# A convolution and a patch-spectrum layer: pairs of images on the partition halves, or one image as two bands

### What is the reference?

```python
# layer 0: 3x3 convolution, weights sign(w) * alpha
x = x + conv3x3(_gn(x), sign(weight) * alpha)
# layer 1, on v = _gn(x)
h = einsum('oc,bchw->bohw', w_in, v)                 # 64 -> 256 channels
f = rfft2(patches_8x8(h)) * fft_filt                 # per channel and frequency
h = unpatch(irfft2(f))
h = depthwise_conv3x3(h, w_dw)                       # 256 channels, 'SAME'
x1, x2 = split(h, 2, axis=1)
x = x + einsum('oc,bchw->bohw', w_out, gelu(x1) * x2)

def _gn(v, G=32, eps=1e-5):
    g = v.reshape(B, G, C // G, H, W)
    m, s = mean(g, axis=(2, 3, 4)), var(g, axis=(2, 3, 4))
    return (g - m) / sqrt(s + eps)
```

### What was edited?

The host now lays each image out as two bands of 56 rows on the partition halves, the lower band upside down, so that the seam is the last row of both. An image has 7 strips, and four images follow one another. The head does 7 strips of image 0 and 4 of image 1; 3 more come in step 1, and steps 4 to 17 have one each. At the seam the convolution reads the other band's last row with extra matmuls, and in the last strip of each image the row beyond the seam is copied by ScalarE (`crossing`) and added by VectorE to the other band (`across`). The taps of the lower band are mirrored. The group sums join the two bands with one matmul of three signed columns. In the head the folds go through four buffers that borrow the room of `v_hi` and `v_lo`; images 1 to 3 are loaded strip by strip. Each image has its own statistics in layer 0 and layer 1.

```diff
-    B, _, H, W = x.shape
-    PAIRS = B // 2
-    STRIPS = H // ROWS
+def build(nc, x, conv_w, alpha, w_in, w_dw, filt, w_out, forward, pick, group, signs, identity, nodes, taps, ext, out):
+    IMAGES, _, pixels = x.shape
+    H = W = math.isqrt(BANDS * pixels)
+    BAND = H // BANDS
+    STRIPS = BAND // ROWS
+    TOTAL = IMAGES * STRIPS
...
+    HALF_BUFS = 2
+    HEAD_BUFS = 4
...
-    CHUNKS = [(s0, s0 + 2) for s0 in range(0, STRIPS - 2, 2)] + [(STRIPS - 2, STRIPS - 1), (STRIPS - 1, STRIPS)]
-    LATE_FROM = SLOTS - STRIPS
-    LATE_STEP = STRIPS - LATE_FROM + OUT + 1
-
-
+    CHUNKS = [[(0, 2), (2, 4), (4, 6), (6, 7)] if n == 0 else [(s, s + 1) for s in range(STRIPS)] for n in range(IMAGES)]
+
+
+    EARLY = 4
     FILL_STEP = 1
-    FILL = (5, 6, 7)
-    EARLY = FILL[-1] + 1
-    CONV_FROM, CONV_TO = 10, 12
-    NORM_STEPS = {CONV_FROM - 2: (EARLY + 1,), CONV_FROM - 1: (EARLY + 2,), CONV_FROM: (EARLY + 3, EARLY + 4), CONV_FROM + 1: (EARLY + 5,)}
-
-
-    FIRST_X1 = 6
-    GROUPX1_AFTER = 9
-    assert EARLY + 2 * (CONV_TO + 1 - CONV_FROM) == STRIPS and STRIPS - FIRST_X1 < GROUPX1_AFTER
-
-    GROUP1_STEP = CONV_TO + 1
+    FILL = (EARLY, EARLY + 1, EARLY + 2)
+    assert FILL[-1] == STRIPS - 1
+    CONV_FROM, CONV_STEPS = 4, 2 * STRIPS
+    NORM_FROM = CONV_FROM - 2
+
+
+    FIRST_X1 = 3
+    GROUPX1_AFTER = STRIPS - FIRST_X1
+    GROUPX_STEP = 2
+    GROUP1_STEP = 4
+    LOAD3_FROM = 2
+    STATS3 = {LOAD3_FROM + 1 + s: (s,) for s in range(STRIPS - 2)} | {LOAD3_FROM + STRIPS - 1: (STRIPS - 2, STRIPS - 1)}
...
+        halves = sb("halves", [128, HALF_BUFS, PARTS, ROWS, PITCH], F16)
...
+        carry = sb("carry", [HC, 2, YB, BANDS, 2, YC])
+        cross = sb("cross", [HC, 2, BANDS, YC])
...
+        def conv_at(step):
+
+            return STRIPS + FILL[-1] + 1 + step - CONV_FROM if 0 <= step - CONV_FROM < CONV_STEPS else None
+
+        def norm_at(step):
+
+            return STRIPS + FILL[-1] + 1 + step - NORM_FROM if 0 <= step - NORM_FROM < CONV_STEPS else None
...
-            load_x(1, 0)
-            load_const(((c_fwd[:], forward), (c_id[:], identity), (c_nodes[:], nodes), (wout_sb[:], w_out)))
-            load_x(1, 1)
+                        (win_sb[C:128, :], w_in), (c_fwd[:], forward), (c_id[:], identity), (c_nodes[:], nodes), (wout_sb[:], w_out)))
+            for s in range(FIRST_X1):
+                load_x(1, s)
             fold_first()
-            load_x(1, 2)
-            for j in range(FIRST, STRIPS):
-                if j % 2 == 0 and 2 + j // 2 < len(CHUNKS):
-                    load_x(1, 2 + j // 2)
-                fold(0, j)
-            for j in range(FILL[0] + 1):
-                fold(1, j)
-            for j in range(FILL[0] + 1, EARLY):
-                fold(1, j)
-
-            def image(n, prev, front, more):
+            ahead = [(1, s) for s in range(FIRST_X1, STRIPS)] + [(2, s) for s in range(STRIPS)]
+            for at in range(FIRST, 2 * STRIPS):
+                fold(at)
+                if at - FIRST < len(ahead):
+                    load_x(*ahead[at - FIRST])
+
+            def image(n, prev, front):
 
                 for t in range(0 if n else 1, STRIPS if front else MID):
-                    if more and t == LATE_STEP:
-
-                        sp.wait_ge(dma_out, 16 * (t - OUT))
-                        for chunk in LATE_CHUNKS:
-                            load_x(n + 1, chunk, late=True)
+                    step = n * STRIPS + t
                     done = item(n, t, OUT, prev, front)
+                    if 0 <= step - LOAD3_FROM < STRIPS:
+                        s = step - LOAD3_FROM
+                        if slot(IMAGES - 1, s) < STRIPS:
+
+                            sp.wait_ge(dma_out, 16 * (slot(IMAGES - 1, s) + 2))
+                        load_x(IMAGES - 1, s)
                     if done:
                         store(*done)
-                    if more:
-                        for j in NORM_STEPS.get(t, ()):
-                            fold(n + 1, j)
-                        if t == FILL_STEP:
-                            fold(n + 1, EARLY)
-
-            for n in range(PAIRS + 1):
-                image(n, n > 0, n < PAIRS, n + 1 < PAIRS)
+                    if norm_at(step) is not None:
+                        fold(norm_at(step))
...
+            def crossing(b, s, third, half):
+
+                if s == STRIPS - 1:
+                    act.wait_ge(pe_y, UNITS * (b * STRIPS + s) + 2 * third + half + 1)
+                    if YB * b + third:
+                        act.wait_ge((dve_k0, dve_k1)[half], YB * b + third)
+                    nc.scalar.activation(cross[:, half], y_of(b, s, third, half)[:, :, EXT - 1, :], ACT.Copy).then_inc(act_cross, 1)
...
+            def across(b, s, third, half, count):
+
+                rows = y_of(b, s, third, half)[:, :, P, :]
+                nc.vector.tensor_tensor(rows, rows, cross[:, half, ::-1], ALU.add).then_inc(count, 1)
...
                     dve.wait_ge(act_y0, y_free(b, s - 1, third))
+                    if s == STRIPS - 1:
+                        dve.wait_ge(act_cross, crossed(b, third, 0))
                     nc.vector.tensor_tensor(edge, edge, carry[:, 0, third], ALU.add).then_inc(dve_c0, 1)
+                    if s == STRIPS - 1:
+                        across(b, s, third, 0, dve_k0)
...
+                    for k in STATS3.get(step, ()):
+                        stats_x(IMAGES - 1, k)
+                    if conv is not None:
+                        convolved(conv, SLOT[2])
                     if fill:
-                        convolved(n + 1, FILL[1], SLOT[3])
-                    weighted(b, s, 2, SLOT[2])
-                    weighted(b, s, 3, SLOT[0])
+                        convolved(STRIPS + FILL[1], SLOT[3])
+                    weighted(b, s, 2, SLOT[0] if conv is not None else SLOT[2])
+                    weighted(b, s, 3, SLOT[2] if conv is not None else SLOT[0])
...
-                convolved(0, j, (SLOT[0], SLOT[1])[j % 2])
-                stats_1(0, j)
+                convolved(j, (SLOT[1], SLOT[0])[j % 2])
+                stats_1(j)
                 if FIRST_X1 + j < STRIPS:
                     stats_x(1, FIRST_X1 + j)
-                if FIRST_X1 + j == STRIPS:
-                    channels_x(1)
+                    if FIRST_X1 + j == STRIPS - 1:
+                        channels_x(1)
                 if j == GROUPX1_AFTER:
                     groups_x(1)
                     shift_x(1)
+                    weights()
             channels_1(0)
             groups_1(0)
-            convolved(1, 0, EARLY_BANKS[0])
+            convolved(STRIPS, EARLY_BANKS[0])
             shift_1(0)
-            stats_1(1, 0)
-            for j in range(1, len(EARLY_BANKS)):
-                convolved(1, j, EARLY_BANKS[j])
-                if j + 1 < len(EARLY_BANKS):
-                    stats_1(1, j)
-            for n in range(PAIRS + 1):
-                image(n, n > 0, n < PAIRS, n + 1 < PAIRS)
+            stats_1(STRIPS)
+            stats_x(2, 0)
+            for j in range(1, EARLY):
+                convolved(STRIPS + j, EARLY_BANKS[j])
+                if j + 1 < EARLY:
+                    stats_1(STRIPS + j)
+                stats_x(2, j)
...
-            def convolution(n, j, bank):
-
+                pe.wait_ge(dve_agg1, 2 * n + 2)
+                nc.tensor.matmul(Z_STEP if n else Z_HEAD, c_group[:], mv1[n][:], start=True, stop=True).then_inc(pe_grp1, 1)
+
+            def convolution(strip_at, bank):
+
+                n, j = divmod(strip_at, STRIPS)
                 for fresh in ((0, 1) if j == 0 else (j + 1,) if j + 1 < STRIPS else ()):
-                    pe.wait_ge(*folded(n, fresh))
+                    pe.wait_ge(*folded(n * STRIPS + fresh))
                 for k, (dy, dx) in enumerate(CENTRE_FIRST):
-                    tap = (dy + 1) * 3 + dx + 1
                     for h in range(2):
                         first = j * ROWS + h * HALF_ROWS
-                        rows = [i for i in range(HALF_ROWS) if 0 <= first + i + dy < H]
-                        at = (n * H + first + rows[0] + dy) % RING
+                        rows = [i for i in range(HALF_ROWS) if 0 <= first + i + dy < BAND]
+                        at = (n * BAND + first + rows[0] + dy) % RING
                         cut = min(len(rows), RING - at)
-                        for i0, m, row in ((rows[0], cut, at), (rows[0] + cut, len(rows) - cut, 0)):
-                            for r in range(IMGS if m > 0 else 0):
+                        runs = [(rows[0], cut, at, False)]
+                        if cut < len(rows):
+                            runs.append((rows[0] + cut, len(rows) - cut, 0, False))
+                        if first + HALF_ROWS - 1 + dy == BAND:
+                            runs.append((HALF_ROWS - 1, 1, (n * BAND + BAND - 1) % RING, True))
+                        for i0, m, row, over in runs:
+                            for r in range(BANDS):
```

(103 more changed lines are left out.)

431 lines of the change are left out of this document (221 added, 210 removed).

### What did one profiled run look like?

The page is one execution under the profiler, slowest core; times in us unless marked ns, Lnnn a source line. Parts: engine busy times, 40 slices in busy tenths (PEclk is TensorE's granted clock), DMA queues, the critical chain, the costliest instruction groups (busy, mean ns, idle before and its releaser), DMA issues.

```text
span 656.8 us, 26477 instructions; the slowest of 8 cores (649.9 to 656.8 us)
## 1 busy us (share of the span) xinstructions
PE 596.1 (91%) x11784; PEld 364.3 (55%) x11784; DVE 573.6 (87%) x747; ACT 416.5 (63%) x576; POOL 464.4 (71%) x233
## 2 busy tenths in 40 slices
PE   0139899999999999999999899999999999999995
PEld 0015666656666655566566456566665666656552
DVE  4776776678999999997797999999999999999995
ACT  0135565357777777777564576777777777777763
POOL 0024454278888888997765788888898888888884
PEclk9998999999999999999999999999999999999999
DMA  8996854310000021122200000000000000000001
GB/s 268 290 243 170 199 124 103 73 30 4 27 31 31 31 100 75 58 60 59 59 31 2 31 31 31 34 27 31 31 26 8 31 31 31 31 31 32 31 31 60
DMA packets 17543, 43.17 MB, mean 66 GB/s; under 512 B 3254, under 2 KB 11288, under 8 KB 17432
## 3 DMA queue, kind: packets, MB, share of 16 engines
q1 hardware_dynamic: 17432, 41.50, 21.5%
HBM read 15.57 MB, written 12.85 MB: 43 GB/s over the span
## 4 chain that ended last, share of the span: by engine, by line
PE 73%; DVE 8%; DMA 7%; issue 4%; ACT 3%; POOL 2%; SPq 1%; POOLq 0%; DVEq 0%
PE PS L1014 24%; PE PS L1000 12%; PE PS L1031 12%; PE PS L968 9%; PE PS L1044 7%; PE PS L989 6%; DMA S<-halves 4%; DMA X<-in_x 3%; DVE v L784 3%; PE PS L979 2%; DVE hf L774 1%; POOL halves L494 1%; ACT halves L549 1%; POOL v_lo L500 1%; DVE bn L757 1%
## 5 line engine op out<-in xcount | busy, mean ns | idle before, releaser
L500 POOL TENSOR_TENSOR v_lo<-v,v_hi 128x1024 f16<-128x1024 f32 x196 | 414.2, 2142 | 100.8 <-ACT v_hi L584 100.5
L784 DVE TENSOR_TENSOR v<-PS,smul 128x1024 f32<-128x1024 f32 x196 | 231.4, 1216 | 2.5 <-PE PS L1014 2.2
L584 ACT ACTIVATE v_hi<-v 128x1024 f16<-128x1024 f32 x196 | 203.3, 1054 | 41.6 <-PE PS L1031 21.3
L1014 PE MATMUL PS<-hf,c_nodes 64*64 64x512 f32 (+1 forms) x1792 | 194.9, 549 | 1.2 <-DVE hf L774 0.7
L1031 PEld LDWEIGHTS PS<-c_ext,v_hi 64*128 64x128 f16 x3360 | 102.8, 94 | 33.4 <-DVE hf L774 19.4
L774 DVE TENSOR_TENSOR hf<-PS,mult 128x1024 f32<-128x1024 f32 (+1 forms) x112 | 118.4, 1080 | 0.0
L1031 PE MATMUL PS<-c_ext,v_hi 64*128 64x60 f16 (+2 forms) x3360 | 110.4, 185 | 6.8 <-ACT carry L608 2.5
L968 PE MATMUL PS<-S,csign 128*64 128x448 f16 (+2 forms) x1068 | 101.3, 349 | 15.6 <-DMA S<-halves 15.4
L1031 PE MATMUL PS<-c_ext,v_lo 64*128 64x60 f16 (+2 forms) x3360 | 109.8, 185 | 0.6 <-issue 0.6
L1000 PE MATMUL PS<-win_sb,xf 64*128 64x256 f32 x784 | 106.0, 395 | 0.8 <-DVE v L784 0.8
L1031 PEld LDWEIGHTS PS<-c_ext,v_lo 64*128 64x128 f16 x3360 | 98.0, 93 | 7.0 <-issue 0.7
(11 more groups left out here) (50 smaller groups left out, 399.9 us busy)
## 6 DMA issues: line engine op xcount, KB each, us to landing
S<-halves SPq DMA_DIRECT2D x104, 114.0 KB, 2.3
X<-in_x SPq DMA_DIRECT2D x12, 896.0 KB, 9.5
out_x<-X SPq DMA_DIRECT2D x23, 448.0 KB, 2.5
X<-in_x SPq DMA_DIRECT2D x4, 448.0 KB, 13.3
out_x<-X SPq DMA_DIRECT2D x3, 392.0 KB, 2.4
out_x<-X SPq DMA_DIRECT2D x2, 504.0 KB, 3.2
S<-halves SPq DMA_DIRECT2D x4, 228.0 KB, 4.2
hf<-in_x SPq DMA_DIRECT2D x1, 896.0 KB, 8.3
```

Of the source, the lines that this page charges most:

```text
L500: nc.gpsimd.tensor_tensor(v_of(v_lo, at), v32_of(b, s, at), v_of(v_hi, at), ALU.subtract).then_inc(pool_vlo, 1)
L584: nc.scalar.activation(v_of(v_hi, at), v32_of(b, s, at), ACT.Copy).then_inc(act_vhi, 1)
L784: nc.vector.tensor_tensor(v32[:, v_buf(b, s, at)], PS[:, bank:bank + 2, :].rearrange("p i (k c) -> p i k c", c=C2), smul[:].unsqueeze(1).u ...
L1014: last = nc.tensor.matmul(PS[img * 64:(img + 1) * 64, bank + patch, col:col + (k1 - k0) * C2], c_nodes[own, which * 64:(which + 1) * 64], ...
```

### How long did it take before?

| | |
|---|---|
| time, median of 3 runs (lowest, highest) | 657.7 us (657.33, 659.57) |
| profiled execution: span of the slowest core | 656.8 us |
| spans of the 8 cores | 649.9 to 656.8 us |
| PE busy | 596.1 us (91%) |
| DVE busy | 573.6 us (87%) |
| POOL busy | 464.4 us (71%) |
| ACT busy | 416.5 us (63%) |
| mean granted TensorE clock, the two dies | 0.996, 0.995 |
| DMA, mean over the span | 66 GB/s |

### What was expected?

The prediction kept TensorE as the bound and summed 657.7 - 10 - 6.5 + 1 + 1.5 + 6 + 3 = 652.7 us. It predicted 652 us, range 644 to 659, with faster at 0.80 and slower at 0.10.

### Did it help?

The kernel now needs 4.6% more time.

The changed kernel takes 688.8 us (median of 4 runs, 687.5 to 690.5) against 658.2 us for the kernel before, measured beside it: a ratio of 1.046, 95% interval 1.042 to 1.050. It is 30.6 us slower. The profiled executions have spans of 687.7 and 656.8 us.

The account below looks back on a forecast made before the run.

Parts of the forecast that it names:

- The start: Head, before the first convolution: only seven strips needed before the group sums, saving 9 to 11 us, entered as 10.
- The head's fold waits: Head, convolutions waiting for folds (9.5 us beyond the start's share): four buffers and smaller loads save 5 to 8 us.
- 1.5 for a filler strip: Head: one filler strip less between group sums and first transforms costs 1 to 2 us, entered as 1.5.
- The seam matmuls of the convolution: Convolution at the seams: about 24 more short matmuls cost 1 us.
- Moved strips cost the same in the steps as in the head: Eight strips moved from head to steps: 3.6 us of TensorE each in either place, so the move saves nothing by itself.
- The bank order: The 14 convolution steps: TensorE waits for VectorE right behind the strip, 0.2 us each, 3 in all.
- The seam and the changes of image: Four image ends: a chain of ScalarE copy, VectorE add and gelu costs 5 to 7 us in all, entered as 6.
- The strongest way to end slower: VectorE becomes the bound in 14 convolution steps, each losing 1 us, and seams cost 3 us each: about 662 us.

### Why was the prediction wrong?

The forecast was 652 us, faster; the kernel took 688.8 us, slower.

**Main cause.** The forecast kept TensorE as the bound of the steps and took VectorE's added work to fit beside it. The amount was about right: a strip with statistics of the next image brought VectorE 3.4 us (20.18 us busy in a step of 21.64, against 16.78 in a step of 17.39 without a strip), where 3.5 was forecast. But that leaves VectorE hardly any room, and the change puts new small operations and waits between it, ScalarE and GpSimd at every change of image. TensorE runs dry behind them: in the 25 steps its idle time rose from 4.8 to 23.7 us. Three places were tested. The largest is the seam between the bands in layer 1: with it left out (a kernel that no longer computes that part) the time was 677.6 us, 11.2 us less. The second is a tiny VectorE operation of the new group sums that waits for GpSimd: made by ScalarE, the kernel took 682.4 us, 6.4 us less. The third is the late group sum of image 1 in the head: with five of its strips loaded ahead, not three, the kernel took 683.7 us, 5.1 us less. All three edits together took it to 668.2 us, 20.6 us less, and 8.9 us above the kernel before, which took 659.3 us beside it.

**The start, 10 us to gain: right.** The first convolution began at 30.30 us in place of 39.84, 9.5 us earlier. The statistics ended at 18.02 us, not at about 16 as forecast, but 8.6 us earlier than before.

**The head's fold waits, 6.5 us to gain: the first step that failed.** Four buffers did remove the 5.24 us wait in front of the second convolution strip (the forecast calls it the third; it is the third fold that is waited for): the first five strips run without a gap. But with 7 strips before image 1, its sums, normalisation and folds have less convolution to hide behind. The new wait was 6.46 us, so the waits for folds behind the first convolution only fell from 9.5 to 7.3 us, and the strip behind the new wait took 5.97 us in place of 3.62. A further new wait of 2.92 us came at the end of step 1, where a product that TensorE needs stands behind 3.25 us of the statistics of image 2. From the first convolution to the third normalisation of patches 9.7 us were lost, the eight moved strips aside, where the forecast had 6.5 gained less 1.5 for a filler strip (a convolution strip between group sums and first transforms). With two more strips loaded ahead this stretch took 79.45 us, not 89.66, so its whole loss went. But the first convolution came 1.9 us later and two later steps took 1.5 and 0.5 us longer, and the kernel gained 5.1 us (7.1 us between the profiled executions).

**The seam matmuls of the convolution, 1 us: too high.** The strip with six extra matmuls at the seam took 3.63 us (42 matmuls), a plain one 3.62 (36).

**Moved strips cost the same in the steps as in the head: nearly.** A strip is 3.6 us of TensorE in the head and 4.25 us in steps 12 to 14, which have one strip each; the kernel before had paid 4.07 for each of its six there. That is 14 x 0.65 = 9.1 us over TensorE's own time, where the kernel before had 6 x 0.45 = 2.7, so 6.4 us more.

**The bank order, 0.2 us a step, 3 us in all: too small.** This is TensorE's wait, shortly behind a strip, until VectorE has taken the strip's result out of its PSUM bank. The trace has it 14 times with 4.9 us in all. It is part of the 6.4 us above and not all of it: with twelve of the strips in pairs, in the order of the kernel before, the kernel took 690.0 us, nothing gained.

**The seam and the changes of image, 6 us: mis-sized.** The seam alone measured 11.2 us. I had priced it by TensorE's waits for kept rows in the kernel before. But copy and add are links of a chain through the queues of ScalarE and VectorE: the copy stood behind a 1.12 us normalisation, VectorE idled 1.60 us for it, and the products that TensorE needs next stand behind the add. A step with an image's last strip and no convolution went from 17.47 us before to 21.45. With the first copy ahead of the normalisation such a step was 1.1 us shorter, so that order is a part of it, the smaller one; the whole kernel took 688.4 us with it, no gain clear of the noise.

**The group sums in the steps: missing from the sum.** The product of means and signs (128 x 3 values) was 0.23 us alone and 1.90 us twice in the steps, when GpSimd was in the middle of a 2.1 us instruction. Both ended together: 471.83 + 1.90 and 471.57 + 2.13 us. The Trainium skill, SBUF — State Buffer, section "SBUF: two separate sides", says that a GpSimd operation and a VectorE operation in a 2-port mode, or one with two SBUF inputs if the GpSimd operation reads SBUF, exclude each other on a shared pair of ports, and that whichever starts later blocks for the whole instruction of the other. By that rule, the trace agrees. The small VectorE operation that makes the shift of the normalisation shows the same: 0.15 us alone, 1.91 us at 326.52.

**The strongest way to end slower** named VectorE as the bound in the 14 convolution steps, 1 us each, and 3 us for each seam: about 662 us. It had the right engine; a convolution step lost 0.65 us, and the seam cost 2.3 to 4.0 us in each of the three steps that work on it. It lacked the head and the group sums, and "slower" stood at a chance of one in ten.

**Open.** 8.9 us remain with all three edits, and they lie in the steps: the 25 steps of that kernel took 15.3 us more than before, the eight moved strips aside, while everything ahead of them was 8.4 us shorter. About 6 of the 15.3 are the higher price of a strip in the steps, as above (14 x 0.62 - 6 x 0.45). About another 6 lie in the five steps that begin with a group sum of the next image: they took 2.1, 1.9, 1.0, 1.0 and 2.4 us more than other steps of their kind, where the kernel before had one such step with 2.2 us. Both are read from the traces; no run isolates either, and some 3 us are not placed at all.

### What carries over to other kernels?

When the first and second engine are 99% and 96% busy in a loop, price a new small operation by the queue positions it ties together, not by its own time: 24 copies of 0.22 us and 24 adds of 0.23 us cost 11.2 us here, because VectorE's next product waits behind them. Count too how often a boundary comes: halving the unit of work doubles the boundaries and halves the work that hides the next unit's statistics, so an early start can be lost before the loop begins. Look whether a small VectorE operation on SBUF lasts up to the end of a long GpSimd instruction, as here (1.90 us in place of 0.23); if so, move it, or give it to ScalarE.

### What did the runs show that was not expected?

A VectorE operation of three columns took 1.90 us instead of 0.23, up to the end of the instruction that GpSimd was running.

TensorE's clock fell to its lower level, 1.2 GHz, in short spells behind thin stretches. In the changed kernel, at the change from step 17 to step 18, from 474 to 475 us TensorE was busy for 0.10 us, and from 477 to 479 its granted clock was 0.50:

```profile
474.00:475.00 1.00, 0.10 (x2) 1.00 0.00 0
475.00:476.00 1.00, 0.61 (x4) 1.00 0.00 0
476.00:477.00 1.00, 0.97 (x4) 0.63 0.00 0
477.00:478.00 1.00, 1.00 (x6) 0.50 0.00 0
478.00:479.00 1.00, 1.00 (x6) 0.50 0.00 0
```

The columns are the stretch, PE busy, granted clock, DMA share and GB/s. The step with this spell took 20.95 us; in the run without the seam, with a step of the same 23.93 us before it, it took 19.45 at full clock. So this spell cost about 1.5 us, and one does not follow every such wait; over the whole span the slowest core's mean clock was 0.983 against 0.997 before.
